# Norm power by a square root on ScalarE, with bias rows, a written-out TensorE program and reordered end steps

## What was changed

Four things change together. The bias b1 of layer 1 is no longer loaded transposed, element by element, straight into its columns; its 64 rows are loaded early, turned by one TensorE transpose in the eighth step and copied by ScalarE. The first weights are loaded one step later. TensorE's program for layer 1's experts is written out instead of a loop of three trips. In the end steps the power of the variance moves from GpSimd to a square root on ScalarE with a reciprocal and a Newton step on VectorE; the shift is computed ahead of the choice of experts; the first matmul of the next output projection is issued before the transpose of the logits; and the last attention rows, ranks and sums are put in another order.

```diff
@@ -224,7 +224,7 @@
 
 
         cE = ExitStack()
-        sb("wdgap", [P, NB, D], f32, cE)
+        b1r = sb("b1r", [P, NB, D], f32, cE)[0:E * HK, 0, 0:P]
         pair = sb("pair", [P, 2, DK, 4 * P], f32, cE)
         gT4 = pair[:, 1, :, :]
         sl4 = sb("sl4", [P, 4 * P], f32, cE)
@@ -258,7 +258,8 @@
         kf = sb("kf", [P, 2, NT], f32, cE)
         t128 = sb("t128", [P, E, CT], f32, cE)
         c8 = sb("c8", [P, E], f32, cE)
-        sb("xgap", [P, 416], f32, cE)
+        sb("xgap", [P, 412], f32, cE)
+        esd = sb("esd", [P, 4], f32, cE)
         xT4 = (sb("xT4", [P, 4, DK, P], f32, cE), pair[:, 0, :, :].rearrange("p k m -> p (k m)").rearrange("p (a k m) -> p a k m", a=4, k=DK))
         cE.close()
         cE1.close()
@@ -479,6 +480,7 @@
                 sp.wait_ge(sem("rows_stored"), 2)
                 sp.wait_ge(sem("consts1"), 1)
                 sp.dma_start(wg1[:, :, 0:E], wgate_in.rearrange("(k p) e -> p k e", p=P)).then_inc(sem("wg1_in"), 16)
+                sp.dma_start(b1r, b1_in.rearrange("e (k p) -> (e k) p", p=P)).then_inc(sem("b1_in"), 16)
 
                 def store(b):
 
@@ -492,13 +494,12 @@
                         sp.wait_ge(sem("gu4_ps"), n - 1)
                         turned_in(n)
                     sp.dma_start(yl[:, n % 2, :, :, :], y_h[n]).then_inc(sem(f"yl_in{n % 2}"), 16)
-                    if n == 13:
+                    if n == 14:
 
                         sp.wait_ge(sem("half_dispatched"), 1)
                         for k in range(DK):
                             sp.dma_start(w1_raw[:, k, :], w1_v[0, k]).then_inc(sem("first_in"), 16)
                         sp.dma_start(w2_raw[:, :, :], w2_v[0]).then_inc(sem("first_in"), 16)
-                        sp.dma_start(b1c[:, :, :], b1_in.rearrange("e (k p) -> p e k", p=P)).then_inc(sem("first_in"), 16)
                 for b in range(NB // 2):
                     store(b)
 
@@ -623,10 +624,6 @@
             nc.gpsimd.memset(tq1[:, :], float(2 * N)).then_inc(sem("consts1"), 1)
             nc.gpsimd.iota(ef[:, 0:E * CT], [[1, E], [0, CT]], base=0, channel_multiplier=0, **io).then_inc(sem("consts1"), 1)
 
-            def pows(n):
-                pool.wait_ge(sem("x1_var"), n + 1)
-                nc.gpsimd.tensor_tensor(erstd[:, :], evar[:, :], half_neg[:, 0:4], ALU.pow).then_inc(sem("x1_rstd"), 1)
-
             def put1(first, last):
 
                 for s_ in range(first, last):
@@ -645,12 +642,10 @@
 
             out = ready = 0
             for n in range(2 * NB):
-                ready += sum(2 * units[u][1] for u in ending(n - 2))
-                early = min(ready, out + 4)
-                put1(out, early)
-                pows(n)
-                out = min(ready, early + 6)
-                put1(early, out)
+                came = sum(2 * units[u][1] for u in ending(n - 2))
+                ready += came
+                put1(out, ready)
+                out = ready
             put1(out, 2 * NT)
 
 
@@ -900,6 +895,11 @@
                 z_norm(2 * NB - 1, a)
 
 
+            def end_sd(n):
+
+                act.wait_ge(sem("x1_var"), n + 1)
+                nc.scalar.activation(esd[:, :], evar[:, :], ACT.Sqrt).then_inc(sem("x1_sd"), 1)
+
             def end_norm(n):
 
                 act.wait_ge(sem("x1_shift"), n + 1)
@@ -938,6 +938,8 @@
 
             def end_lg(n):
                 act.wait_ge(sem("lx1_ps"), n + 1)
+                if n == 8:
+                    nc.scalar.activation(b1c[:, :, :].rearrange("p e k -> p (e k)"), bank[7][:, 2 * P:2 * P + E * HK], ACT.Copy).then_inc(sem("b1c"), 1)
                 nc.scalar.activation(lg1[:, 4 * n:4 * n + 4, :], bank[7][:, 3 * P:4 * P].rearrange("p (t e) -> p t e", t=4)[:, :, 0:E],
                                      ACT.Copy).then_inc(sem("lg1"), 1)
 
@@ -957,6 +959,7 @@
                     end_lg(n - 1)
                 if more:
                     end_silu(n + 1)
+                end_sd(n)
                 end_norm(n)
             for j in range(2):
                 end_nT(2 * NB - 1, j)
@@ -964,11 +967,12 @@
             end_lg(2 * NB - 1)
 
             for hi, raw, k in ((w1h0, w1_raw, 1), (w2h0, w2_raw, 2)):
-                act.wait_ge(sem("first_in"), 64)
+                act.wait_ge(sem("first_in"), 48)
                 nc.scalar.activation(hi[:, :, :], raw[:, :, :], ACT.Copy).then_inc(sem("w_high"), 1)
 
+            act.wait_ge(sem("b1c"), 1)
             act.sem_inc(sem("hf"), 2)
-            act.wait_ge(sem("first_in"), 64)
+            act.wait_ge(sem("first_in"), 48)
             nc.scalar.activation(warm[:, :], part[:, :], ACT.Sigmoid)
 
             def high(n):
@@ -1295,12 +1299,15 @@
             def out_bank(a):
                 return bank[4 + a // 2][:, (a % 2) * D:(a % 2 + 1) * D]
 
-            def end_out(n):
-                pe.wait_ge(sem("gT4"), n * 2 + 2)
-                if n:
-                    pe.wait_ge(sem("x1_sum"), n)
+            def end_out(n, part):
+                if part == 0:
+                    pe.wait_ge(sem("gT4"), n * 2 + 2)
+                    if n:
+                        pe.wait_ge(sem("x1_sum"), n)
                 for a in range(4):
                     for k in range(DK):
+                        if (a == 0 and k == 0) != (part == 0):
+                            continue
                         nc.tensor.matmul(out_bank(a), gT4[:, k, a * P:(a + 1) * P], woT[:, k, :], start=(k == 0 and a % 2 == 0), stop=False, skip_group_check=True)
 
             def end_shared(n):
@@ -1334,6 +1341,9 @@
 
             def end_lx(n):
                 pe.wait_ge(sem("lt1"), n + 1)
+                if n == 8:
+                    pe.wait_ge(sem("b1_in"), 16)
+                    nc.tensor.transpose(bank[7][:, 2 * P:2 * P + E * HK], b1r, ident[0:E * HK, 0:E * HK])
                 nc.tensor.transpose(bank[7][:, 3 * P:4 * P], lt1[:, :], ident[:, :]).then_inc(sem("lx1_ps"), 1)
 
             def end_ranks(u):
@@ -1361,7 +1371,9 @@
             end_gu(0)
             for n in range(2 * NB):
                 more = n + 1 < 2 * NB
-                end_out(n)
+                if n < 2:
+                    end_out(n, 0)
+                end_out(n, 1)
                 if more:
                     end_zT(n + 1)
                 for u in ending(n - 2):
@@ -1375,16 +1387,18 @@
                     end_gu(n + 1)
                 if n:
                     end_logits(n - 1)
+                    if more:
+                        end_out(n + 1, 0)
                     end_lx(n - 1)
             n = 2 * NB - 1
+            end_rows(n, 0)
             end_ranks(NU - 2)
-            end_att(0, 2)
-            end_rows(n, 0)
             end_rows(n, 1)
             end_logits(n)
             end_lx(n)
-            end_att(2, NB - 1)
+            end_att(0, 1)
             end_ranks(NU - 1)
+            end_att(1, NB - 1)
             end_att(NB - 1, NB)
 
 
@@ -1420,13 +1434,9 @@
                 down2(e, n, r, jb % 2)
 
             pe.wait_ge(sem("att_add"), NB)
-            with pe.Fori(0, E // 2 - 1) as t:
-                for r in range(2):
-                    for jb in range(4):
-                        block2(t * 2 + r, None, r, jb)
-            for r in range(2):
+            for e in range(E):
                 for jb in range(4):
-                    block2(E - 2 + r, None, r, jb, r == 1 and jb == 3)
+                    block2(e, None, e % 2, jb, e == E - 1 and jb == 3)
 
         @block.vector
         def _(dve):
@@ -1826,8 +1836,14 @@
 
             def shift(n):
 
-                dve.wait_ge(sem("x1_rstd"), n + 1)
-                y.run(v.scalar_tensor_tensor(out=enb[:, :], in0=emv[:, :, 0], scalar=-1.0, in1=erstd[:, :], op0=ALU.mult, op1=ALU.mult))
+                dve.wait_ge(sem("x1_sd"), n + 1)
+                r0, rv, rr = (est[:, :, i] for i in range(3))
+                y.run(v.reciprocal(r0, esd[:, :]))
+                y.run(v.tensor_tensor(rv, r0, evar[:, :], ALU.mult))
+                y.run(v.tensor_tensor(rr, r0, rv, ALU.mult))
+                y.run(v.scalar_tensor_tensor(out=rv, in0=rr, scalar=-3.0, in1=r0, op0=ALU.add, op1=ALU.mult))
+                y.mark(v.tensor_scalar(erstd[:, :], rv, -0.5, None, ALU.mult))
+                y.run(v.scalar_tensor_tensor(out=enb[:, :], in0=emv[:, :, 0], scalar=0.5, in1=rv, op0=ALU.mult, op1=ALU.mult))
                 dve.sem_inc(sem("x1_shift"), 1)
 
             def end_hidden(n):
@@ -1934,26 +1950,26 @@
                 more = n + 1 < 2 * NB
                 for u in ending(n - 2):
                     end_slots(u)
-                if more:
+                if more and n:
                     end_experts(n + 1, 0)
                 end_sum(n)
                 stats(n)
+                if not n:
+                    end_experts(1, 0)
                 if more:
                     end_experts(n + 1, 1)
                 else:
                     end_tokens(0, NB - 1)
+                shift(n)
                 for u in ending(n - 1):
```

(5 more changed lines are left out.)

## The computation

```python
xn = _layernorm(x)
x = x + L0_attn(xn) + L0_ffn(xn)   # state space + gelu + W_out; 8 experts, top 2, and a shared expert
xn = _layernorm(x)
x = x + L1_attn(xn) + L1_ffn(xn)   # softmax over one head; routed network below

def L1_ffn(x, wg, w1, b1, w2, b2):          # E = 8, K = 2, H = 1024
    logits = xt @ wg
    topv, topi = top_k(softmax(logits), K);  topv = topv / sum(topv)
    pos = running count of each expert, first choices of all tokens before second ones
    disp[topi, pos] += xt                   # where pos < capacity = K * N // E
    h = relu(einsum('ecm,emh->ech', disp, w1) + b1[:, None, :])
    y = einsum('ech,ehm->ecm', h, w2) + b2[:, None, :]
    return sum(gate * y[topi, pos])
```

## The kernel as it stood

| | |
|---|---|
| time, median of 3 (lowest, highest) | 1570.58 us (1567.73, 1576.33) |
| the profiled execution, its span | 1579.96 us, 1578.3 us |
| granted TensorE clock, mean | 0.954 |
| busy: PE, DVE, ACT, POOL | 92%, 67%, 40%, 54% |
| the end steps, about | 577 to 790 us of the span |
| layer 1's experts on TensorE | from 826.70 us to the end |

### Profiler output for the unedited kernel

One profiled execution on the slowest core, in us unless ns is written; L12 is line 12 of the kernel. 1 busy time (PEld: TensorE's weight loads), 2 busy tenths in 40 slices (PEclk: granted clock), 3 DMA queues, 4 the chain that ended last, 5 costly groups with the idle time before them and its releaser, 6 DMA issues.

```text
span 1578.3 us, 34672 instructions
## 1 busy us (share of the span) xinstructions
PE 1447.4 (92%) x11141; PEld 1232.7 (78%) x11143; DVE 1061.9 (67%) x2605; ACT 634.6 (40%) x1441; POOL 847.2 (54%) x789
## 2 busy tenths in 40 slices
PE   6788899999999989996739999999999999999996
PEld 6687888777777766664528899899888889989995
DVE  5664112267777757885886777869787796977773
ACT  4855013356666656774423223222322232332231
POOL 2127776366666624775643645546464545646442
PEclk8999669999999999998869999999999999999998
DMA  7624659855556455667276534352352435345311
GB/s 204 227 85 128 193 169 282 234 189 183 183 172 193 150 178 181 205 228 181 105 223 171 115 69 110 75 99 71 95 114 64 76 91 111 81 100 115 72 45 37
DMA packets 241895, 221.05 MB, mean 140 GB/s; under 512 B 119756, under 2 KB 199700, under 8 KB 241768
## 3 DMA queue, kind: packets, MB, share of 16 engines
q1 hardware_dynamic: 196488, 118.63, 30.4%
q0 software_dynamic: 41168, 100.43, 19.7%
q10 hardware_dynamic: 4112, 0.26, 0.2%
HBM read 133.14 MB, written 87.84 MB: 140 GB/s over the span
## 4 chain that ended last, share of the span: by engine, by line
PE 52%; DVE 6%; SPq 2%; issue 2%; DMA 1%; ACT 1%; POOL 1%; DVEq 0%; POOLq 0%; ACTq 0%
PE bank L1413 23%; PE bank L1400 23%; PE bank L1304 1%; PE bank L1309 1%; PE bank L1292 1%; SPq L501 1%; DVE xn L1845 1%; SPq L455 1%; DMA yl<-expert_rows 1%; PE bank L1318 1%; DVE yb L1871 1%; DVE yb L1856 1%; DVE est L1816 1%; PE bank L1354 1%; PE bank L1283 0%
## 5 line engine op out<-in xcount | busy, mean ns | idle before, releaser
L991 ACT ACTIVATE hf<-bank,b1c 128x512 f32<-128x512 f32 x256 | 176.3, 689 | 452.4 <-PE bank L1400 366.1
L1413 PE MATMUL bank<-w2h,hTl 128*128 128x256 f32 x1024 | 290.0, 283 | 0.0
L1413 PE MATMUL bank<-w2l,hTh 128*128 128x256 f32 x1024 | 290.0, 283 | 0.0
L1413 PE MATMUL bank<-w2h,hTh 128*128 128x256 f32 x1024 | 290.0, 283 | 0.0
L2006 DVE TENSOR_TENSOR hTl<-hf,hTh 128x512 fp32r<-128x512 f32 x256 | 239.0, 934 | 8.8
L1400 PE MATMUL bank<-fTh,w1h 128*128 128x512 f32 x512 | 206.8, 404 | 29.5 <-DVE fTl L1997 24.6
L698 POOL DMA_INDIRECT fp<-out_dram,idxu x128 | 144.0, 1125 | 165.1 <-issue 88.0
L706 POOL DMA_INDIRECT out_dram<-fp,idxu x128 | 130.6, 1020 | 189.4 <-DVEq L2022 158.0
L1400 PE MATMUL bank<-fTl,w1h 128*128 128x512 f32 x512 | 203.8, 398 | 0.0
L1400 PE MATMUL bank<-fTh,w1l 128*128 128x512 f32 x512 | 202.9, 396 | 0.0
L608 POOL DMA_INDIRECT expert_rows<-ey,eidx x136 | 143.7, 1057 | 109.5 <-DVE ey L1772 72.9
(11 more groups left out here) (296 smaller groups left out, 2600.4 us busy)
## 6 DMA issues: line engine op xcount, KB each, us to landing
er<-dispatched SPq DMA_DIRECT2D x34, 518.0 KB, 5.6
th<-conv_kernels SPq DMA_DIRECT2D x32, 512.0 KB, 6.7
yl<-expert_rows SPq DMA_DIRECT2D x16, 1024.0 KB, 7.9
fq<-dispatched SPq DMA_DIRECT2D x128, 128.0 KB, 4.0
turned_rows<-xt SPq DMA_DIRECT2D x32, 256.0 KB, 2.6
xr<-in_L_attn_x_dram SPq DMA_DIRECT2D x16, 512.0 KB
out_dram<-yb SPq DMA_DIRECT2D x8, 1024.0 KB, 6.9
wr<-in_L_ffn_w_dram POOLq DMA_DIRECT2D x14, 512.0 KB, 7.3
```

The lines of the kernel that those rows point to most:

```text
L991: nc.scalar.activation(hf[:, j % 2, :], bank[2 + j % 2][:, :], ACT.Relu, bias=b1c[:, ds(e, 1), j]).then_inc(sem("hf"), 1)
L1413: last = nc.tensor.matmul(o, x, y[r][:, j, :], start=(j == 0 and i == 0 and a % 2 == 0), stop=(j == HK - 1 and i == 2), skip_group_check=True)
```

## Measured

The edit cost 1.8% of the run time.

The changed kernel took 1605.05 us (median of 4 runs, 1603.01 to 1607.43) against 1573.45 us before: a ratio on record of 1.0181, 95% interval 1.0151 to 1.0211, so it is slower by 1.8% (the two medians by themselves differ by 31.6 us, 2.0%, which lies inside the interval). The profiled execution took 1603.01 us with a span of 1601.4 us, 23.1 us more than the one before.

The account below looks back on a forecast made before the run. End steps: TensorE nearly full beside ScalarE and VectorE chains that release the normalization; experts: TensorE alone. Summed 51 + 4 - 18 - 8 = 29 us slower, with waits that may lower the clock; predicted 1597 us, range 1552 to 1616.

Parts of the forecast that it names:

- The predicted 29 us: Whole kernel: slower by 51 + 4 - 18 - 8 = 29 us; chance of slower 0.60.
- the steps: End steps: later normalization and choice delay ten steps with a choice and five without, 51 us in all.
- the tail: After the last slots: the attention sums moved there cost about 4 us more.
- the bias: Scattered bias load removed: issuer held 16.84 us, product idle 11.57 us; 18 us back with the slow aftermath.
- the written-out program: Layer 1's experts: writing out TensorE's loop removes 4.9 us of issue gaps, 8 us with slower matmuls behind them.
- its own table load: ScalarE in the end steps: the square root behind the SiLU should need its own table, a load of 1.28 us.
- Its terms from the SiLU's end to the normalization: Shown end step: load 1.28, root about 0.2, six VectorE operations of 0.16, hand-overs; normalization about 679.9 instead of 678.73.
- The prices per step: End steps: about 3.9 us later in a step with a choice, 2.4 us in one without.
- TensorE is nearly full there: Sixteen end steps: TensorE nearly full, with ScalarE's SiLU and VectorE's statistics, choice and shift running beside it.
- a falling clock: The added waits may let TensorE's clock fall; no separate term in the sum.
- the choice's delay: VectorE in the end steps: the choice begins after the shift, costs some 3 us more; product and rank matmuls wait.

Follow-up runs that it names:

- the order alone: Changed kernel with the power back on GpSimd, the shift still ahead of the choice: 1571.68 us, ratio 0.9953 to the kernel before.
- the root alone: Changed kernel with the choice back ahead of the shift, the square root kept on ScalarE: 1586.97 us, ratio 1.0049 to the kernel before.
- the other four kernels: Changed kernel with power back on GpSimd (0.9953), choice ahead of the shift (1.0049), copy for the root (1.0032), or power and choice both put back (0.9895).

## Looking back

### Why the prediction was right, and which terms were mis-sized

**The cause.** The kernel lost because the square root stands behind the SiLU on ScalarE with a table of its own to load and six VectorE operations behind it, and because the choice of experts was put behind the shift that waits for it. With the power on GpSimd and the choice ahead of the shift, and all else of the change kept, the time was 1.05% below before; with both as in the change it was 1.81% above. The end steps took 190.5 us with both parts put back in this way and 236.5 us after the change, so this part costs 46.0 us.

**Forecast and measured.** 1597 us (1552 to 1616) was forecast and 1605.05 measured, slower as said. The predicted 29 us stand beside 31.6 us between the medians and 23.1 us between the two profiled spans. The time named is not quite the sum: 29 us on the 1570.58 known then make 1599.6. That the sum comes so near owes something to luck: costs of 55 us were forecast (the steps and the tail) and 47.2 measured in the stages, gains of 26 forecast (the bias and the written-out program) and 22.7 or less measured, so the misses partly cancel.

**The loop of an end step.** The argument followed ScalarE's order: logits, load, SiLU, load, root, then six VectorE operations, then the normalization. It gave the added root its own table load; the trace has it, 1.28 us behind the SiLU in every step but the last, and with a copy in place of the root, which needs no load, the end steps were 23.1 us shorter. Its terms from the SiLU's end to the normalization add up to 2.98 us (679.70 in its step, where it wrote 679.9); the trace has 2.69. The prices per step were 3.9 us with a choice and 2.4 without, the latter given without a sum, 6.3 for two steps; the traces have 31.8 instead of 24.65, so 7.2. Over all steps 51 us were forecast and 46.0 measured. The term that was too large is the late steps, each with a choice of its own, which were taken at the full 3.9: they took 17.0 us where they take 14.2 with both parts put back (means of three), and the last interval lost only 1.0. So the last five intervals lost 12.6 us for 19.5 forecast, and the first ten 33.4 for 31.5. The premise that TensorE is nearly full there holds up to 700 us (busy 0.95 of the time from 577); over all the end steps of the kernel before, with the wait for the transfer in them, it was 0.84.

**TensorE's clock.** The forecast named a falling clock as possible and put it at nothing. A part of the loss is just that. In the end steps TensorE was busy 183.7 us after the change and 169.3 with both parts put back, for the same matmuls, at a mean granted clock of 0.92 and 0.97; so 14.4 of the 46.0 us are slower matmuls, and 31.6 are idle time. The rows of the end steps (us, then busy time of PE, PEld, DVE, ACT and POOL, granted clock, share and rate of the transfers), first of the changed kernel, then of the one with both parts put back:

```profile
578.49:814.97 236.48, 183.65 (x1001) 129.42 (x1001) 164.82 (x626) 148.46 (x311) 108.25 (x109) 0.92 0.48 157
```

```profile
586.46:776.95 190.49, 169.26 (x1005) 119.84 (x1002) 155.69 (x565) 126.46 (x281) 124.10 (x125) 0.97 0.59 195
```

**Two parts that cost more than their sum.** Putting only the power back on GpSimd left the end steps at 201.1 us, putting only the choice back left 214.8, both 190.5. The prediction had put the choice's delay on top of the root's, and so it was: 10.6 and 24.3 us alone, 46.0 together. But it did not see that the choice in front had a use of its own. It fills VectorE's wait for the power, whoever makes it: on GpSimd the power began 2.87 us after the variance was there (655.74 to 658.61), behind scatters, and with the shift first VectorE waited 2.06 us for it. Of the 11 us that the two cost beyond their sum, 4 are TensorE's slower matmuls: it was busy 175.0 us with the order alone, 173.9 with the root alone, 169.3 with neither and 183.7 with both.

**The bias.** The forecast gave 18 us for taking out the bias transfer, which had held the issuer of transfers for 16.84 us. With the bias in rows, and with the power on GpSimd and the choice ahead of the shift again, the end steps were 16.5 us shorter than before; 14.7 of that is the one interval between normalizations that had held the wait (28.72 to 13.99 us). The mechanism held, and the size was somewhat too large.

**The written-out program.** The forecast said 8 us for writing out TensorE's loop: 4.9 of issue gaps, the rest for slower matmuls behind each. The experts' stretch went from 751.6 to 745.4 us, 6.2 less, and in the other four kernels with the same program it took 747.3 to 749.9, 1.7 to 4.3 less. Before, six or seven matmuls behind each of the two gaps (2.39 us at 1013.51, 2.55 at 1199.35) took about 0.63 instead of 0.39 us, so the gaps were priced about right. The step that failed is the assumption that the written-out program leaves no gap there: the issue gaps are gone, but one wait of 2.5 us for ScalarE stands in the trace after the change (2.2 to 2.8 in the other four); why ScalarE was late there stays open.

**The tail.** 4 us were forecast for the attention sums that were moved behind the last choice's slots (the places of its rows with the experts), and 1.2 measured from the last normalization to the experts. The sums do cost VectorE more there (six in 13.28 us after the last slots, before four in 8.88), but the last slots came 13.4 us after the last normalization and not 16.9, since TensorE made the last ranks 0.1 us after the choice (825.17 to 825.28) where attention products had stood ahead of them for 2.7 us (798.15 to 800.86), and VectorE's first two sums no longer stood ahead of that choice. The step that failed is that only the sums' later place was counted and not what it freed.

**What a change of table cost.** GELU, SiLU and root in turn took three loads in every step but the last. The SiLU began 1.29 us after its load began, and the load began 0.02 us after the copy of the logits ended. With a copy in place of the root, that copy began 0.49 us after the SiLU had begun; the root, with its load, began 1.91 us after it. So a switch cost 1.3 to 1.4 us of ScalarE's time. The Trainium skill, "ScalarE: Activation LUTs", section "Table sets: the hidden batching unit", advises to batch activations by set and not by function; this case's traces agree, as the end steps were 23.1 us shorter without the third load of each step. The section "What ACT_TABLE_LOAD costs" has about 1283 ns for the load and about 1380 ns more for a drain. The trace has the 1.28 us, and in place of a second part 0.14 us at most. Here the measurement decides.

### What to carry to other kernels

A chain that moves to another engine takes its place in that engine's queue; cost it from the work ahead of it in the queue and from what its consumer does meanwhile, not from the operation's own time: the root took 0.2 us, and moving it there made the end steps 24.3 us longer even with the choice of experts ahead of the shift. Work that is ready early is best put ahead of a wait and not behind it: here the choice of experts filled the wait for the power, and moving it behind the shift cost 10.6 us with the power on GpSimd and 21.7 with the root on ScalarE. When a change has several parts, undo them one by one and together, since two losses of 10.6 and 24.3 us made 46.0.

### What the runs showed of the hardware that was not expected

A granted clock of 1.00 is TensorE's upper level, 2.4 GHz; a mean below it says that a part of the stretch ran at 1.2 GHz. Between 600 and 700 us it was 1.00 before the change and 0.93 after, where the shared expert's eight matmuls took 2.57 us behind TensorE's wait of 4.17 us; before they took 1.89. In the kernel with the root kept and the choice ahead, TensorE waited 2.0 to 2.2 us ahead of the same matmuls in each of these steps, they took 1.89 us each time, and the clock of the stretch stayed at 1.00; so there its waits cost only themselves:

```profile
668.17 0.66 PE L1325 MATMUL bank<-ident,xn 128*128 128x128 f32 x4 [1.99 <-ACT xn L907]
...
668.66 1.89 PE L1316 MATMUL bank<-sdn,hT 128*128 128x256 f32 x8
```

The length of one wait does not settle it. With the power back on GpSimd and the shift first, the clock of the same stretch was 0.93, and in one step the eight matmuls took 3.27 us behind a wait of 1.92 us. The windows' rows (us, busy time of the engines, granted clock, share and rate of the transfers), of the kernel before, of the changed one and of the one with the choice ahead:

```profile
600.00:700.00 100.00, 93.83 (x570) 67.73 (x563) 82.00 (x282) 71.34 (x155) 68.08 (x69) 1.00 0.63 206
```

```profile
600.00:700.00 100.00, 81.05 (x452) 57.29 (x450) 67.81 (x248) 65.57 (x133) 47.95 (x48) 0.93 0.51 161
```

```profile
600.00:700.00 100.00, 85.30 (x507) 60.16 (x506) 78.97 (x292) 73.78 (x157) 49.96 (x50) 1.00 0.52 175
```
